# Graph attention layer on eight cores: more dummy matmuls, v spread as a cast and a remainder, and a new order and split of the last chunk

### What is the reference?

```python
type_sum = adj @ x                                   # adj is 0/1, 3327 x 3327; x is 3327 x 512
attn_a = sigmoid(concat([type_sum, x], 1) @ Wa.T + ba)
attn_b = sigmoid(concat([type_sum, x], 1) @ Wb.T + bb)
h = x @ W_sa
scores = (h @ a_left)[:, None] + (h @ a_right)[None, :]
e = where(adj != 0, exp(-leaky_relu(scores, 0.01)), 0)
x_a = (e / (e.sum(1) + 1e-5)) @ h
x_b = adj @ (x @ W_gcnb) + b_gcnb
out = layernorm(x + sigmoid(attn_a * x_a + attn_b * x_b))    # all float32
```

### What was edited?

Twelve dummy products run ahead of the sum of v instead of eight. v is no longer spread in float32: ScalarE writes v times a constant rounded to float32r (`v_hi`), VectorE writes the remainder (`v_lo`), and each half is spread by two float32r passes, with two dummies between the `hi` and the `lo` passes. `spread_l` comes ahead of the fourth tile's z2, and the first tile's `weights_lo` ahead of the second `right`. In the last chunk `gather` of the chunk before comes ahead of `gated_p2`, and the first half's row is added ahead of the second half's mix. VectorE normalises the first half of the last chunk alone; ScalarE does the second in two dependent passes.

```diff
@@ -38,7 +38,7 @@
 E_RING = 4
 LEAD = 6
 SPLIT_AHEAD = 7
-WARM = 8
+WARM = 12
 FILL = 3
 ROWS = 5
 
...
@@ -117,7 +117,7 @@
         ident = sb("ident", [P, P])
         ones = sb("ones", [P, P])
         a_col = sb("a_col", [P, KT, 2])
-        pick = sb("pick", [P, 2, P])
+        pick = sb("pick", [P, 2, P], F32R)
         r_col = sb("r_col", [P, TILES])
         c_col = sb("c_col", [P, TILES])
         l_col = sb("l_col", [P, CHUNKS])
...
@@ -143,7 +143,8 @@
         z1_hi, z1_lo = (t[:, 0:KT, 0:OWN] for t in (x_hi, x_lo))
 
         w_t = q
-        diag_row, warm, a_wide, v_both = (y[:, n, :] for n in range(4))
+        diag_row, warm, a_wide = (y[:, n, :] for n in range(3))
+        v_hi, v_lo = (z2_hi[:, :, :].rearrange("p k i -> p (k i)")[:, n * D:(n + 1) * D] for n in range(2))
 
         bank = [ctx.enter_context(nc.psum_tensor(f"bank{k}", [P, D], F32)) for k in range(8)]
         z1, z2 = bank[0:4], bank[4:8]
...
@@ -262,7 +264,7 @@
                     if c < CHUNKS - 1:
                         sp.wait_ge(chunk_ready, c + 1)
                     else:
-                        sp.wait_ge(last_ready, n + 1)
+                        sp.wait_ge((last_ready, last_by_act)[n], 1)
                     sp.dma_start(out[c, :, cols], y[0:CH, c, cols]).then_inc(stored, 16)
             sp.wait_ge(stored, 16 * (CHUNKS + 1))
 
...
@@ -368,7 +370,7 @@
 
 
             act.wait_ge(v_summed, 1)
-            nc.scalar.mul(v_both, v_bank[:, :], -STEEP).then_inc(v_both_ready, 1)
+            nc.scalar.mul(v_hi, v_bank[:, :], -STEEP).then_inc(v_hi_ready, 1)
             split_hi(0)
             split_hi(1)
             act.wait_ge(v_r_spread, 1)
...
@@ -426,6 +428,14 @@
                         .then_inc(tanh_ready, 1)
                 if c > 0:
                     normalise(c - 1)
+            last = CHUNKS - 1
+            m, yb = moment[0:CH, last, :], y[0:CH, last, HALVES[1]]
+            act.wait_ge(centred, 2)
+            act.wait_ge(moments[last], 3)
+            nc.scalar.activation(yb, yb, ACT.Copy, scale=m[:, 3:4]).then_inc(half_scaled, 1)
+            act.wait_ge(half_scaled, 1)
+            act.wait_ge(moments[last], 5)
+            nc.scalar.activation(yb, yb, ACT.Copy, scale=m[:, 5:6]).then_inc(last_by_act, 1)
 
         @block.tensor
         def _(pe):
...
@@ -443,11 +453,16 @@
                                            stop=(o == KT - 1))
                 ins.then_inc(v_summed, 1)
 
-            def spread_v(h, into, done):
+            def spread_v_hi(h, into):
 
                 pe.wait_ge(pick_ready, h + 1)
-                pe.wait_ge(v_both_ready, 1)
-                nc.tensor.matmul(into[:, :], pick[:, h, :], v_both, start=True, stop=True).then_inc(done, 1)
+                pe.wait_ge(v_hi_ready, 1)
+                nc.tensor.matmul(into[:, :], pick[:, h, :], v_hi, start=True, stop=False)
+
+            def spread_v_lo(h, into, done):
+
+                pe.wait_ge(v_lo_ready, 1)
+                nc.tensor.matmul(into[:, :], pick[:, h, :], v_lo, start=False, stop=True).then_inc(done, 1)
 
             def spread_l():
                 pe.wait_ge(l_diag_ready, 1)
...
@@ -538,13 +553,16 @@
             fill(WARM)
             sum_v()
             fill(FILL)
-            spread_v(1, v_l_bank, v_l_spread)
-            spread_v(0, v_r_bank, v_r_spread)
+            spread_v_hi(1, v_l_bank)
+            spread_v_hi(0, v_r_bank)
+            fill(FILL - 1)
+            spread_v_lo(1, v_l_bank, v_l_spread)
+            spread_v_lo(0, v_r_bank, v_r_spread)
             for j in range(3):
                 first_z2(j)
                 second_z2(j)
+            spread_l()
             first_z2(3)
-            spread_l()
             second_z2(3)
             for j in range(4, LEAD):
                 first_z2(j)
...
@@ -650,6 +668,9 @@
             for h in range(2):
                 nc.vector.tensor_scalar(pick[:, h, :], ones[:, :], ident[:, h * P // 2:h * P // 2 + 1], None,
                                         ALU.mult).then_inc(pick_ready, 1)
+            dve.wait_ge(v_hi_ready, 1)
+            nc.vector.scalar_tensor_tensor(v_lo, v_bank[:, :], -STEEP, v_hi.bitcast(F32), ALU.mult, ALU.subtract) \
+                .then_inc(v_lo_ready, 1)
             split_lo(0)
             dve.wait_ge(v_l_spread, 1)
             left(0)
...
@@ -666,8 +687,8 @@
             split_lo(4)
             mask(0)
             split_lo(5)
+            weights_lo(0)
             right(1)
-            weights_lo(0)
             split_lo(6)
 
             for j in range(TILES):
...
@@ -764,10 +785,9 @@
                 dve.wait_ge(moments[c], 4)
                 nc.vector.tensor_scalar(m[:, 5:6], m[:, 4:5], -0.5, 1.5, ALU.mult, ALU.add).then_inc(moments[c], 1)
                 dve.wait_ge(moments[c], 5)
-                for n, cols in enumerate(pieces_of(c)):
-                    dve.wait_ge(centred, n + 1)
-                    nc.vector.tensor_scalar(y[0:CH, c, cols], y[0:CH, c, cols], m[:, 3:4], m[:, 5:6], ALU.mult,
-                                            ALU.mult).then_inc(last_ready, 1)
+                dve.wait_ge(centred, 1)
+                nc.vector.tensor_scalar(y[0:CH, c, HALVES[0]], y[0:CH, c, HALVES[0]], m[:, 3:4], m[:, 5:6], ALU.mult,
+                                        ALU.mult).then_inc(last_ready, 1)
 
 
             last, whole = CHUNKS - 1, slice(0, D)
...
@@ -778,12 +798,12 @@
                     spread(c - 1)
                 mix(c, 0, whole)
                 add_row(c, 0, whole)
+            gather(last - 1, 0, whole)
             gated_p2(last)
-            gather(last - 1, 0, whole)
             spread(last - 1)
             mix(last, 0, HALVES[0])
+            add_row(last, 0, HALVES[0])
             mix(last, 1, HALVES[1])
-            add_row(last, 0, HALVES[0])
             gather(last, 0, HALVES[0])
             add_row(last, 1, HALVES[1])
             gather(last, 1, HALVES[1])
```

More of the change, by code:

```diff
@@ L163, in adj_resnorm_kernel @@
             sem(n) for n in ("warm_ready", "ident_zero", "ident_ready", "ones_ready", "consts_ready"))
-        a_spread, pick_ready, v_summed, v_both_ready, v_l_spread, v_r_spread, v_r_ready = (
-            sem(n) for n in ("a_spread", "pick_ready", "v_summed", "v_both_ready", "v_l_spread", "v_r_spread",
-                             "v_r_ready"))
+        a_spread, pick_ready, v_summed, v_hi_ready, v_lo_ready, v_l_spread, v_r_spread, v_r_ready = (
+            sem(n) for n in ("a_spread", "pick_ready", "v_summed", "v_hi_ready", "v_lo_ready", "v_l_spread",
+                             "v_r_spread", "v_r_ready"))
         l_dots, l_diag_ready, l_spread, l_row_ready = (
@@ L189, in adj_resnorm_kernel @@
         moments = [sem(f"moments{c}") for c in range(CHUNKS)]
-        chunk_ready, centred, last_ready = sem("chunk_ready"), sem("centred"), sem("last_ready")
+        chunk_ready, centred, half_scaled, last_ready, last_by_act = (
+            sem(n) for n in ("chunk_ready", "centred", "half_scaled", "last_ready", "last_by_act"))
         block = ctx.enter_context(nc.Block())
```

### What does the profiler show before the change?

The page is one execution under the profiler, slowest core; times in us unless marked ns, Lnnn a source line. Parts: engine busy times, 40 slices in busy tenths (PEclk is TensorE's granted clock), DMA queues, the critical chain, the costliest instruction groups (busy, mean ns, idle before and its releaser), DMA issues.

```text
span 145.2 us, 2132 instructions; the slowest of 8 cores (142.9 to 145.3 us)
## 1 busy us (share of the span) xinstructions
PE 136.5 (94%) x682; PEld 123.4 (85%) x682; DVE 110.7 (76%) x243; ACT 70.3 (48%) x147; POOL 22.4 (15%) x66
## 2 busy tenths in 40 slices
PE   7899999999999999999999999999999999999910
PEld 7445998999999999999999999999999677777900
DVE  2004959999999999999999999995893684655773
ACT  3005536566666656565666666434540729031240
POOL 7940001122111111111000000000000000135160
PEclk9999999999999999999999999999999999999997
DMA  4699999579564446475442412000000000001103
GB/s 30 233 326 304 301 309 330 169 182 242 172 148 141 163 128 197 103 237 138 147 147 72 144 72 72 5 0 0 0 2 0 0 5 0 0 13 50 59 0 117
DMA packets 10820, 17.28 MB, mean 119 GB/s; under 512 B 1713, under 2 KB 5249, under 8 KB 10809
## 3 DMA queue, kind: packets, MB, share of 16 engines
q1 hardware_dynamic: 7065, 11.61, 29.0%
q0 software_dynamic: 3744, 5.54, 13.6%
HBM read 16.29 MB, written 0.85 MB: 118 GB/s over the span
## 4 chain that ended last, share of the span: by engine, by line
PE 87%; DMA 3%; DVE 3%; issue 2%; POOL 2%; ACT 1%; POOLq 0%; SPq 0%; DVEq 0%; ACTq 0%
PE bank L465 21%; PE bank L497 14%; PE bank L498 13%; PE bank L499 13%; PE bank L530 5%; PE bank L532 4%; PE bank L531 4%; PE bank L442 4%; DMA q<-w_sa_t_dram 3%; PE bank L474 2%; POOL moment L312 2%; PE bank L481 2%; PE bank L450 1%; PE bank L511 1%; PE bank L523 1%
## 5 line engine op out<-in xcount | busy, mean ns | idle before, releaser
L497 PE MATMUL bank<-e_hi,x_hi 128*128 128x416 f32 x104 | 36.5, 351 | 0.1
L498 PE MATMUL bank<-e_lo,x_hi 128*128 128x416 f32 x104 | 36.4, 350 | 0.0
L499 PE MATMUL bank<-e_hi,x_lo 128*128 128x416 f32 x104 | 36.4, 350 | 0.0
L346 ACT ACTIVATE e_hi<-u,c_col 128x416 fp32r<-128x416 f32 x26 | 16.7, 644 | 33.3 <-DVE u L613 29.0
L465 PE MATMUL bank<-adj,x_lo 128*128 128x416 f32 x80 | 28.0, 350 | 0.0
L465 PE MATMUL bank<-adj,x_hi 128*128 128x416 f32 x80 | 28.0, 350 | 0.0
L276 POOL DMA_DIRECT2D adj<-adj_t_dram x26 | 13.9, 560 | 50.2 <-DVE u L613 30.8
L497 PEld LDWEIGHTS bank<-e_hi,x_hi 128*128 128x128 f32 x104 | 19.5, 188 | 0.6 <-DVE e_lo L618 0.4
L499 PEld LDWEIGHTS bank<-e_hi,x_lo 128*128 128x128 f32 x104 | 19.5, 188 | 0.2
L498 PEld LDWEIGHTS bank<-e_lo,x_hi 128*128 128x128 f32 x104 | 19.5, 188 | 0.2
L588 DVE TENSOR_TENSOR x_lo<-stage,x_hi 128x512 fp32r<-128x512 f32 x22 | 15.2, 692 | 3.5 <-ACT x_hi L323 3.5
(11 more groups left out here) (99 smaller groups left out, 181.0 us busy)
## 6 DMA issues: line engine op xcount, KB each, us to landing
stage<-x_dram SPq DMA_DIRECT2D x22, 256.0 KB, 2.9
adj<-adj_t_dram POOLq DMA_DIRECT2D x26, 208.0 KB, 7.6
q<-w_sa_t_dram SPq DMA_DIRECT2D x4, 256.0 KB, 5.2
x_own<-x_dram SPq DMA_DIRECT2D x4, 256.0 KB, 8.9
stage<-w_gcnb_dram SPq DMA_DIRECT2D x4, 256.0 KB, 3.1
stage<-w_sa_dram SPq DMA_DIRECT2D x4, 256.0 KB, 2.9
out_dram<-y SPq DMA_DIRECT2D x3, 208.0 KB
w_row<-w_gate_row_dram SPq DMA_DIRECT2D x2, 256.0 KB, 17.4
```

The lines of the kernel that those rows point to most:

```text
L346: nc.scalar.activation(e_hi[:, j % E_RING, :], u[:, j % U_RING, :], ACT.Copy, scale=c_col[:, j:j + 1]) \
L497: nc.tensor.matmul(z1[k][:, 0:OWN], hi[:, d], e_hi[:, s, :], start=(j == 0), stop=False)
L498: nc.tensor.matmul(z1[k][:, 0:OWN], hi[:, d], e_lo[:, s, :], start=False, stop=False)
L499: ins = nc.tensor.matmul(z1[k][:, 0:OWN], lo[:, d], e_hi[:, s, :], start=False, stop=(j == LAST))
```

### How fast was the old version?

| what | value |
|---|---|
| three runs: median (lowest to highest) | 161.21 us (147.30 to 161.22) |
| the profiled execution: its time | 147.06 us |
| the profiled execution: span of its slowest core | 145.3 us (all cores 142.9 to 145.3) |
| mean granted TensorE clock of the cores | 0.983 to 0.993 |
| busy share of the span: TensorE / VectorE / ScalarE / GpSimd | 94% / 76% / 48% / 15% |
| share of the chain that ended last: TensorE / DMA / VectorE | 87% / 3% / 3% |

### Did it help?

| | kernel before | changed kernel |
|---|---|---|
| executions at first | 161.21, 161.22, 147.30, 146.96 us | 161.76, 161.41, 161.54, 161.24 us |
| median | 154.25 us | 161.47 us |

The account below looks back on a forecast made before the run. TensorE, without a gap from about 24 us, was taken to bound the kernel, leaving the start and tail to gain. 147.06 - 1.4 (start) - 0.4 (tail) = 145.3 us, range 144.2 to 146.9.

Parts of the forecast that it names:

- the starting point of the sum: Whole kernel: gains were subtracted from 147.06 us, the time of the profiled execution of the kernel before.
- the three gains that were forecast: Sum of v at full pace -1.4 us, float32r spread of v -0.4 us, tail -0.4 us.
- The start: First 24 us: -1.4 us in all, from sum of v -1.4, spread -0.4 and 0.4 given back to loads.
- The sum of v at full pace: Start on TensorE: twenty-four dummy passes fill the 1.38 us idle; eight passes take 3.9 us, not 5.29: -1.4 us.
- An earlier start meets loads: Start: tile 4's split already waited 1.09 us for its load, so 0.4 us of the gain is given back.
- The changed orders: Start: two changed orders move the first e_lo, ready at 24.04 us, ahead so it does not hold TensorE; no separate size.
- The float32r spread: Start: four 0.49 us passes become four short ones with two dummies; VectorE's remainder partly hides behind the dummies: -0.4 us.
- TensorE carries the start to the end: From about 24 us TensorE has no gap, so the start's gain is kept if VectorE and the loads keep up.
- The tail: Last 8 us: earlier gather and add bring about 0.2 us, ScalarE's parallel normalise a little: -0.4 us in all.
- The rival named in the forecast: Start: dummies overrun w_sa_t's landing (+0.4 us), remainder delays l_row and first e_lo (+0.3 us): 147.8 us; no chance of its own.

### Why was the prediction wrong?

The forecast was 145.3 us, from 144.2 to 146.9, and 161.47 us was measured.

**The main cause of the measured time is the granted TensorE clock, not work that the change adds.** In one and the same execution of the changed kernel four cores were granted the full clock to the last product (one of them but for 3.4 us) and took 143.1 to 145.3 us, and four were granted 0.81 from about 11.5 us on and took 159.1 to 160.0. From the first z1 product (the sum over the attention weights) to the last projection TensorE needs 114.25 us on core 0 and 129.34 us on core 3, 15.1 us more: nearly all of the 15.6 us between their spans. Run again later on three chips, the changed kernel itself took 145.78, 145.99 and 145.54 us (medians), with 29 of 33 executions between 145.19 and 147.59 us, and 0.9929, 0.9947 and 0.9906 times the kernel before beside it.

**The step that failed is the starting point of the sum.** The forecast was built "for an execution like the profiled one", 147.06 us, and its range had no term for the clock. Two of the three times of the kernel before stood at 161.21 and 161.22 us, 9.4% above the third, and the page with a clock of 0.98 to 0.99 belongs to the third. Those two told that this kernel is at times held at 161 us, before any change; a forecast of the time needed a chance for that. The clocks of these two were not recorded; a later execution of the kernel before at 161.96 us had four cores at 0.816 to 0.835.

At full clock the change gains 1.1 to 1.5 us on the three chips (medians of 146.97 to 147.07 us before, 145.54 to 145.99 after), where 1.8 were forecast. That this falls inside the stated range is partly luck: of the three gains that were forecast one brought nothing and one about half, as told below.

The Trainium skill, TensorE: Matmul & The Clock Gate, section "Seeing it yourself", describes a peak-current limiter that takes a die to 13/16 of the clock once several of its cores run dense matmuls. The level agrees: 13/16 is 0.81, as granted here. The rest does not: cores went down in neighbouring pairs (2 and 3, 4 and 5, 6 and 7) while the other pair of their die stayed at 0.97 or more, and in most executions all eight cores ran dense products for 114 us at a mean granted clock of 0.98 to 0.99.

**Does the change make the lower clock likelier? Open.** Where both ran later on the same chips, 4 of 33 executions of the changed kernel were near 161 us, and of the kernel before 1 of 71, with one more (153.31 us) at mean clocks of 0.90 and 0.95 on two pairs; this leans that way on few events. No single part was found that draws it: no lowered execution came with twelve dummies alone (0 of 11) or with 24 dummies (0 of 12 in the changed kernel, 0 of 6 in the one before), though at a rate of 4 in 33 no such execution in eleven would come about one time in four. The short float32r spread isn't needed for it, since one of eight executions was at 161.61 us without it; nor is the change, since the kernel before met it too.

**The start: -1.4 us forecast; at full clock the first z1 of the slowest core came 0.3 to 1.1 us sooner** (24.08 us before, 22.95 to 23.75 in the three repeats). Its terms one by one:

- The sum of v at full pace. Eight passes were to take 3.9 instead of 5.29 us; they took 3.60 where the loads had landed. Right in mechanism, on the slowest core. But the forecast took the slowest core for all: before, the first z1 started at 24.08 us on two cores and already at 21.83 to 22.84 on the other six. The traces' clock records show why: their first entry, at the full clock, comes at 9.48 and 10.16 us on those two cores, after most of the sum, and at 4.0 to 7.1 us on the six. With twelve dummies it comes by 7.3 us on every core of all four profiles of the changed kernel and of the one with the dummies alone, and in the first repeat the first z1 starts at 22.22 to 23.23. The change draws in the late cores and leaves the others. It is not safe against a late load: where TensorE had to wait 2.03 us for one inside the sum, in the first execution, the clock went to 0.50 for 3.4 us and z1 came at 24.47.
- "An earlier start meets loads", sized at 0.4 us given back, was a real limit where it counts. The first z1 follows the left scores, for which VectorE needs all own tiles of the core; on the core with the latest z1 of each repeat it idled 0.53, 0.53 and 0.14 us for the last of these loads. On most other cores it did not wait for that load. The halves of the change do not add up: twelve dummies alone gave 145.86 us, the changed kernel with eight dummies 145.91, both together 145.54 to 145.99. That this limit is the reason is likely, but not shown.
- The changed orders were to keep the first e_lo (the remainder of the first attention weights) from holding TensorE, at no cost. It does not hold it any more: it is ready about 1 us before z1 on most cores, where z1 followed it by 0.05 us before. But there was a cost. Moving the spread of the left scores ahead of the fourth tile's z2 makes TensorE wait for those scores (0.2 to 1.3 us, on half of the cores or more) and leaves more z2 behind them: z1 starts 5.98 us after their row on VectorE, against 5.46 on the cores before where the row was the limit. With that one move undone z1 came 5.34 to 5.65 us after the row, and the kernel took 145.43 us, against 145.99 on the same chip; the traces account for about 0.2 us of that, since TensorE then waits once more for an e_lo, and the intervals of the two ratios overlap.

The float32r spread, forecast at -0.4 us, brought nothing that can be measured: with v spread in float32 again the kernel took 145.56 us. It saves nothing on TensorE: the four float32 passes held it 1.39 us from their start to the next product, not the 1.95 that their durations add up to, and the four short passes with the two dummies between hold it 1.46.

**After the start**, the stretch from the first z1 to the last product is fixed at full clock, 114.34 to 114.36 us before and 114.2 to 114.3 after, so the forecast that TensorE carries the start to the end held.

**The tail: -0.4 us forecast, about -0.2 us measured.** From TensorE's last product to the end of the span it is 6.75 us before and 6.57 to 6.60 in the four profiles of the changed kernel (medians of the cores). The moments of the last chunk do come 0.2 us sooner, as forecast (1.93 us after the last product on core 0, 2.14 before), but ScalarE's two passes take 0.51 us each, not 0.42, and end 0.26 us after VectorE's half on core 0.

**The rival named in the forecast**, dummies that overrun the loads, does not occur with twelve; with 24 it does: the sum starts at 7.9 to 9.4 us and the kernel takes 147.55 us.

### What carries over to other kernels?

Look at the single times and the granted clock of each core before a sum is made: where times of one kernel lie 9% apart, the forecast needs a chance for each group, and a ratio between them says nothing of the change until cores of equal clock are compared. A gain at the start counts on the slowest core, and only down to the next limit, here, on the core that came last, the arrival of its last own tile. Put a product that waits for another engine behind work that fills the wait, as the kernel before did with its left scores.

### What did the runs show of the hardware?

In every execution that shows it the lower clock of 0.81 came in whole pairs of neighbouring cores. In the profiled one it set in between 11.2 and 11.6 us on four cores and did not go back up while products ran. It cost less than its share: 13% in the dense stretch (129.34 against 114.25 us), where a pace of 0.81 throughout would cost 23%. TensorE's product of 416 columns starts every 0.19 us at full clock and every 0.21 at 0.81.

A granted 1.00 in a row at the very start is not a measured clock. The clock record of each core begins only with its first entry, at 4.0 to 10.2 us in the profiles of both kernels, and until then the rows print 1.00. The pace tells more: the sixteen dummy passes at the start of the kernel before took 3.78 us, 0.24 each, and the six after the sum of v 0.67 us, 0.11 each.
